# A two-layer decoder kernel: new order of the attention stages, self-attention mask by a minimum after the exponential, context values worked out in the linear-attention stage

## Chip, core and metric

The kernel runs on one core of one Trainium2 chip. The metric is device time in microseconds (us): the median of several executions, with the lowest and highest beside it. The engines named below are TensorE (PE; PEld is its weight load), VectorE (DVE), ScalarE (ACT), GpSimd (POOL) and SyncE (SP). SP and ACT can issue transfers (DMAs) from their own instruction rows; POOL can too.

## What is computed

A pre-layernorm decoder of two layers over x (16 sequences, 128 positions, width 256) and a context (16, 128, 192), all float32. Cut to what matters here:

```python
# layer 0
q = softmax(ln(x) @ Wq.T + bq, 64 wide, 16 heads), averaged over the heads
k, v = layernorm(ln(x) @ Wk.T + bk), layernorm(ln(x) @ Wv.T + bv)
x = x + q @ cumsum(k outer v) / sqrt(position + 1)              # linear attention, along axis 0 (16 long)
q, k, v = ln(x) @ Wq + bq, context @ Wk + bk, context @ Wv + bv   # cross attention, 16 heads of 16
x = x + softmax(q k.T / 4) v @ Wo + bo
x = x + one of 8 experts per token (256 -> 1024 -> 256, relu)     # chosen by a gate
# layer 1
q, k, v = split(ln(x) @ Wqkv.T + bqkv)                           # self attention, 16 heads of 16
x = x + softmax(q k.T / 4 where 0 <= i - j < 64, else 0) v @ Wout.T + bout
x = x + perceiver cross attention (4 heads of 64) and then an adapter chosen per sequence
```

## The kernel before

The program has five stages, each a function with one instruction row per engine, written out by hand, with semaphores between the engines and a barrier between the stages: `linear_attention` (0 to 156 us), `softmax_attention(k, 0)` which is the cross attention (156 to 343), `route` and `experts` (343 to 577), `softmax_attention(k, 1)` which is the self attention (577 to 780), and `perceiver` (780 to 1025). Each stage works on 16 tiles of 128 rows by 256 columns.

`pipeline(eng, tiles, lag, work)` makes a software pipeline: in step s, the code under `st.has(j)` handles tile s - j. The lag is the largest j, so that many more steps than tiles are run. The first steps are unrolled, then a loop of pairs of steps, then the last ones unrolled. What stands first in `work` is issued first, and an engine runs its row strictly in order: `wait_ge` holds up everything behind it on that engine, `after` is a `wait_ge` left out where the count is not positive, and `hold` adds an empty instruction after it.

In the linear stage (lag 4) a step holds, on PE: two transposes of the normalised tile xn into the bank p_xt (L534), the attention product of an older tile (gram times v, L541, into p_out), the q projection in two halves (bias row L523, matmuls L525), two transposes of q and k (L557), the k and v projection (L566, L569), and the gram product (L575, into p_out). ACT copies p_xt to xn_t (L392), centres and scales k and v (L399 to L406), takes the exponential of q (L408) and copies the turned q and k (L414, L415). DVE does the statistics, the sums and the masks, POOL the inverse roots, gains and the normalised probabilities. SP loads the weights of later stages during this stage: the lists of the cross attention's weights, and then w1 and w2 of the eight experts (L330, L331), 1 MB each. Afterwards it writes x back in the order of sequences (L339), from where the cross attention reads it.

In the two attention stages (lag 3) a step holds, on PE: q and k projections (L854), the value product of probabilities and v (L886) for the tile one step older, scores (L900) for the row maxima, the turning back of the value product (L909), the value projection (L916), transposes of the attention (L923) and of xn (L931), output projection (L943), the transpose of the maxima (L948), scores again, transposed (L955), and the subtraction of the maxima by a matmul (L961). In the cross attention the context tile is transposed too (L935, L936: 128 and 64 rows). In the self attention a mask (0 or a large negative number) is added to the scores by matmuls of 128x512 (L863), four before L900 and four before L955. ACT takes the exponentials (L715, four of 128x512 per tile), and copies v (L733), the turned attention (L739) and the transposed inputs (L745, L746). DVE adds the expert output (L798, self attention only), does the statistics (L802), the maxima (L782, four per tile), the division, and q with its bias (L790), and adds the output to x (L831). PSUM banks p_s0 to p_s3 hold both kinds of scores in turn.

## Time and profile before

| | |
|---|---|
| median of 3 runs | 1031.41 us (1030.73 to 1032.81) |
| the profiled execution | 1027.1 us |
| its span, first to last instruction | 1025.4 us |
| mean granted TensorE clock | 0.925 |
| PE busy | 871.5 us (85%) |
| PEld busy | 649.9 us (63%) |
| DVE busy | 556.6 us (54%) |
| ACT busy | 393.2 us (38%) |
| POOL busy | 287.2 us (28%) |

The busy shares are averages over five stages with different limits, so they are read stage by stage: in one stretch of a loop, an engine whose busy time nearly fills the stretch sets the pace there. A timeline lists the work of one engine in order of time, and in brackets the idle time before a piece of work with what ended it; the difference of two starts includes what lies between. Consecutive instructions of one line are put together with their count (an f32 matmul counts more than once). The profiled execution is 4.3 us below the median of the runs.

### The profile page before, as it was taken

The page shows a single profiled execution, that of the slowest core. Times are in us where ns is not written, and L with a number is a line of the kernel's source. Part 1 is how long each engine was busy: PE and PEld are TensorE (multiplying, and loading weights), DVE is VectorE, ACT ScalarE, POOL GpSimd, SP SyncE. Part 2 cuts the span into 40 slices and gives each one's busy share as a digit, 9 for nine tenths or more (in the row PEclk, how much of TensorE's full clock was granted, in tenths as well). Part 3 has the DMA queues.
Part 4 walks back from the last instruction along what each step waited for, and adds up shares of the span by engine and source line. Part 5 has one row for each costly group of instructions (what it writes and reads, how often), then busy time and mean ns, then how long its engine had stood idle before and what let it go on. Part 6 is the DMA issues. An engine that isn't in the chain of part 4 may idle for free. (4 is left out here: it accounts for less than half of the span.)

```text
span 1025.4 us, 22889 instructions
## 1 busy us (share of the span) xinstructions
PE 871.5 (85%) x7649; PEld 649.9 (63%) x7650; DVE 556.6 (54%) x1409; ACT 393.2 (38%) x1108; POOL 287.2 (28%) x454
## 2 busy tenths in 40 slices
PE   4888856999999734999999499999995599999985
PEld 2444424777777633999999367777773366666663
DVE  3999973555555532343433255545541467777753
ACT  1444431445444410212121033434332367776752
POOL 1666641111110342000000222111202454444321
PEclk9999975999999756999999799999998899999986
DMA  5796003000000011111112400000000000000000
GB/s 173 269 377 206 15 21 103 10 14 8 12 8 2 1 42 62 37 36 36 36 36 67 144 17 12 17 10 10 5 1 16 5 13 9 19 20 18 14 12 31
DMA packets 37873, 49.78 MB, mean 49 GB/s; under 512 B 4852, under 2 KB 32404, under 8 KB 37688
## 3 DMA queue, kind: packets, MB, share of 16 engines
q1 hardware_dynamic: 34312, 40.07, 11.8%
q0 software_dynamic: 2640, 7.21, 2.1%
q10 hardware_dynamic: 864, 1.76, 0.5%
q8 instruction: 33, 0.54, 0.2%
q14 instruction: 24, 0.20, 0.1%
HBM read 36.68 MB, written 12.33 MB: 48 GB/s over the span
## 5 line engine op out<-in xcount | busy, mean ns | idle before, releaser
L782 DVE TENSOR_REDUCE a_smax<-a_p_s 128x4 f32<-128x512 f32 x128 | 82.0, 683 | 53.5 <-PE a_p_s L900 53.5
L790 DVE TENSOR_SCALAR a_q_t<-a_p_q,constants,a_q_bias 128x128 f32<-128x128 f32 x128 | 43.8, 405 | 99.8 <-PE a_p_q L854 99.8
L715 ACT ACTIVATE a_prob<-a_p_s 128x512 f32<-128x512 f32 x128 | 66.1, 602 | 68.6 <-PE a_p_s L961 68.6
L1290 PEld LDWEIGHTS e_p_h<-e_xs_t,e_w_now 128*128 128x128 f32 x736 | 87.3, 195 | 2.0 <-issue 0.9
L1290 PE MATMUL e_p_h<-e_xs_t,e_w_now 128*128 128x128 f32 x736 | 87.5, 278 | 0.5 <-issue 0.5
L1276 PE MATMUL e_p_y<-w,e_hidden_t 128*128 x368 | 83.2, 379 | 0.0
L170 POOL TENSOR_SCALAR a_rstd<-a_mv 128x1 f32<-128x1 f32 x32 | 6.1, 189 | 250.9 <-DVE a_mv L805 250.9
L1276 PEld LDWEIGHTS e_p_y<-w,e_hidden_t 128*128 128x128 f32 x368 | 68.1, 190 | 8.6
L1212 ACT ACTIVATE e_hidden_t<-e_p_h,e_b_now 128x128 f32<-128x128 f32 x92 | 26.3, 369 | 112.1 <-PE e_p_h L1290 112.1
L1228 DVE TENSOR_SCALAR e_hidden_t<-e_p_h,e_b_now 128x128 f32<-128x128 f32 x92 | 25.9, 344 | 73.7 <-PE e_p_h L1290 73.7
L525 PE MATMUL l_p_q<-l_wq,l_xn_t 128*128 128x512 f32 x128 | 61.4, 603 | 0.0
L1194 POOL DMA_DIRECT2D experts_output<-e_y x23 | 12.5, 543 | 167.3 <-DVE e_y L1246 167.3
L1440 POOL TENSOR_TENSOR p_norm<-p_norm,constants 128x12 f32<-128x12 f32 x16 | 37.2, 2323 | 29.2 <-DVE p_norm L1628 29.2
L854 PE MATMUL a_p_kv<-a_in_t,attention_weights 128*128 128x128 f32 (+1 forms) x256 | 45.1, 303 | 0.0
L733 ACT COPY a_v<-a_p_kv 128x256 f32<-128x256 f32 x32 | 11.9, 373 | 83.9 <-PE a_p_kv L916 83.9
L943 PE MATMUL a_p_pv<-attention_weights,a_att_t 128*128 128x256 f32 x128 | 36.2, 405 | 5.6 <-ACT a_att_t L739 5.3
L854 PEld LDWEIGHTS a_p_kv<-a_in_t,attention_weights 128*128 128x128 f32 (+1 forms) x256 | 36.3, 198 | 6.1 <-issue 0.7
L854 PE MATMUL a_p_q<-a_in_t,attention_weights 128*128 128x128 f32 x256 | 38.9, 297 | 1.3 <-ACT a_in_t L746 0.8
L525 PEld LDWEIGHTS l_p_q<-l_wq,l_xn_t 128*128 128x128 f32 x128 | 24.9, 194 | 23.6 <-issue 21.2
L900 PEld LDWEIGHTS a_p_s<-a_k_t,a_q_t 32*128 32x128 f32 x1024 | 32.6, 190 | 10.9 <-issue 10.9
L900 PE MATMUL a_p_s<-a_k_t,a_q_t 32*128 32x128 f32 x1024 | 38.5, 287 | 0.8 <-issue 0.8
L886 PE MATMUL a_p_pv<-a_prob,a_v 128*32 128x128 f32 x1024 | 37.2, 276 | 1.7 <-ACT a_prob L715 1.7
(263 smaller groups left out, 2010.3 us busy)
## 6 DMA issues: line engine op xcount, KB each, us to landing
w<-in_w_w SPq DMA_DIRECT2D x16, 1024.0 KB, 13.0
tokens_by_expert<-l_zero SPq DMA_DIRECT2D x23, 128.0 KB, 3.3
e_xs<-tokens_by_expert SPq DMA_DIRECT2D x23, 128.0 KB, 2.0
experts_output<-e_y POOLq DMA_DIRECT2D x23, 128.0 KB, 2.0
x<-in_x_seq SPq DMA_DIRECT2D x4, 512.0 KB, 5.2
x_by_sequence<-x SPq DMA_DIRECT2D x16, 128.0 KB, 1.7
x<-x_by_sequence SPq DMA_DIRECT2D x4, 512.0 KB, 6.3
out<-p_result SPq DMA_DIRECT2D x16, 128.0 KB, 1.7
```

Source lines behind the costliest of these rows:

```text
L525: t = nc.tensor.matmul(o, xt[:, i, :], wq[:, i, c * 512:(c + 1) * 512], start=False, stop=i == KD - 1)
L715: nc.scalar.activation(prob[:, i, :], p_s[i][:], ACT.Exp).then_inc(exp_ready, 1)
L782: nc.vector.tensor_reduce(smax[:, i, 0:4], halves(p_s[i][:]), AX.X, ALU.max).then_inc(max_ready, 1)
L790: t = nc.vector.tensor_scalar(q_t[:, half, parity], p_q[:, half * P:(half + 1) * P], k.const("parity")[:, parity:parity + 1], q_bias[:, ha ...
L854: t = nc.tensor.matmul(o, wt[0:rows, i, at:at + P], in_t[0:rows, chunk, :], start=i == 0, stop=i == KD - 1)
L886: t = nc.tensor.matmul(p_pv[at:at + 32, h // 4 * P:(h // 4 + 1) * P], v1[:, h, :], prob[:, i, j * P:(j + 1) * P], start=True, stop=True)
L900: t = nc.tensor.matmul(p_s[i][:, j * P:(j + 1) * P], q_t[strip(i), half, parity, :], k_t[strip(i), half, :], start=cross, stop=True, skip_ ...
L943: t = nc.tensor.matmul(o, att_t[:, i, :], wo[:, i, :], start=i == 0, stop=i == KD - 1)
L1212: t = nc.scalar.activation(hidden_t[:, j, :], p_h[:, j * P:(j + 1) * P], ACT.Relu, bias=b1_now[:, st.slot(0), j:j + 1])
L1276: t = nc.tensor.matmul(p_y[:, 0:D], hidden_t[:, j, :], k.w2[:, bass.ds(e, 1), j, :].rearrange("p a n -> p (a n)"), start=False, stop=j == ...
L1290: t = nc.tensor.matmul(o, w1_now[:, s, i, j * P:(j + 1) * P], xs_t[:, i, :], start=i == 0, stop=i == KD - 1)
L1440: nc.gpsimd.tensor_tensor(norm[:], norm[:], k.const("root"), ALU.pow).then_inc(norm_steps, 1)
```

## The change

In the linear stage each step also takes one context tile (it does not depend on x): PE transposes it into the second half of p_xt, ACT copies it to `ctx_t`, and at the end of the step PE works out the context's values (ctx_t times Wv) into the first half of p_xt. ACT copies them to `values`. ACT issues three transfers per step: the load of the context tile for two steps later, and the stores of ctx_t (128 KB) and of the values with their column of ones (256 KB) to DRAM. The attention product goes to the head of the step. Wv of the cross attention is loaded by ACT's queue ahead of the loop instead of SP's.

In the attention stages the order is new, and the lag is 5 instead of 3. q, k and v have two buffers. In the cross attention SP loads ctx_t and the values from DRAM, and the transposes and the value projection are left out. Its first load of x covers one tile instead of four. In the self attention the second mask is left out; instead DVE takes, after the exponential, the minimum of each probability with a large number where it is kept and 0 where it is masked (`cap_masked`). The value product waits for that. POOL, and not DVE, adds the expert output.

PE's row in the loop of the linear stage, one step; the names are `l_p_*` for PSUM banks, `l_token` and `l_ctx_t` for the context tile before and after it is turned. Before:

```order
L534 MATMUL l_p_xt<-constants,l_xn 128x128 x2
L541 MATMUL l_p_out<-l_v,l_gram 128x256
L523 MATMUL l_p_q<-bias_rows,constants 128x512
L525 MATMUL l_p_q<-l_wq,l_xn_t 128x512 x2
L523 MATMUL l_p_q<-bias_rows,constants 128x512
L525 MATMUL l_p_q<-l_wq,l_xn_t 128x512 x2
L557 MATMUL l_p_qkt<-constants,l_qk 64x128 x2
L566 MATMUL l_p_kv<-bias_rows,constants 128x320
L569 MATMUL l_p_kv<-l_wkv,l_xn_t 128x320 x2
L575 MATMUL l_p_out<-l_qk_t 128x128
```

Now:

```order
L576 MATMUL l_p_xt<-constants,l_xn 128x128 x2
L578 MATMUL l_p_xt<-constants,l_token 128x128
L579 MATMUL l_p_xt<-constants,l_token 64x128
L559 MATMUL l_p_q<-bias_rows,constants 128x512
L561 MATMUL l_p_q<-l_wq,l_xn_t 128x512 x2
L559 MATMUL l_p_q<-bias_rows,constants 128x512
L561 MATMUL l_p_q<-l_wq,l_xn_t 128x512 x2
L596 MATMUL l_p_qkt<-constants,l_qk 64x128 x2
L605 MATMUL l_p_kv<-bias_rows,constants 128x320
L608 MATMUL l_p_kv<-l_wkv,l_xn_t 128x320 x2
L614 MATMUL l_p_out<-l_qk_t 128x128
L621 MATMUL l_p_xt<-attention_weights,l_ctx_t 128x256 x2
```

The attention product has left its place behind the transposes (it now stands ahead of them), and the two context transposes and the value matmuls (L621) have come in, the latter at the end.

ACT's row in the same stage, at the end of one step and the start of the next. Before:

```order
L414 COPY l_qk_t<-l_p_qkt 64x128
L415 ACTIVATE l_qk_t<-l_p_qkt,cols 64x128
L133 REGISTER_ALU
L133 COMPARE_AND_BRANCH
L392 COPY l_xn_t<-l_p_xt 128x256
L399 ACTIVATE l_qk<-l_p_kv,l_less_mean 128x64
L401 ACTIVATE l_v<-l_p_kv,l_less_mean 128x256
```

Now (of the unrolled steps):

```order
L442 COPY l_values<-l_p_xt 128x16x16
L446 DMA context_turned<-l_ctx_t 128x256
L448 DMA context_values<-l_values 128x512
L408 COPY l_xn_t<-l_p_xt 128x256
L410 COPY l_ctx_t<-l_p_xt 128x128
L411 COPY l_ctx_t<-l_p_xt 64x128
L413 DMA l_token<-in_ctx 128x192
```

Between two steps stand the copy of the values and two stores, and behind the first copy of a step two more copies and a load.

PE's row in the cross attention, from the value product's end on. Before:

```order
L900 MATMUL a_p_s<-a_k_t,a_q_t 128x128 x16
L909 MATMUL a_p_pv<-constants,a_pv_t 128x128 x4
L916 MATMUL a_p_kv<-attention_weights,a_in_t 128x256 x2
L923 MATMUL a_p_q<-constants,a_att 128x128 x2
L928 REGISTER_ALU
L931 MATMUL a_p_in<-constants,a_xn 128x128 x2
L934 ISA
L935 MATMUL a_p_in<-constants,a_token 128x128
L936 MATMUL a_p_in<-constants,a_token 64x128
L943 MATMUL a_p_pv<-attention_weights,a_att_t 128x256 x2
L947 REGISTER_ALU
L948 MATMUL a_p_q<-constants,a_smax 128x128
```

Now, the step's head and its end (`a_ctx_t` is read from DRAM):

```order
L928 MATMUL a_p_in<-constants,a_att 128x128 x2
L945 MATMUL a_p_kv<-a_ctx_t,attention_weights 128x128 x4
L953 MATMUL a_p_pv<-attention_weights,a_att_t 128x256 x2
L969 MATMUL a_p_s<-a_k_t,a_q_t 128x128 x16
...
L1003 MATMUL a_p_q<-a_in_t,attention_weights 128x128 x4
L1008 REGISTER_ALU
L1013 MATMUL a_p_in<-constants,a_xn 128x128 x2
L1020 MATMUL a_p_pv<-constants,a_pv_t 128x128 x4
L1025 REGISTER_ALU
L1030 MATMUL a_p_kv<-constants,a_smax 128x128
L1036 MATMUL a_p_s<-a_q_t,a_k_t 128x256 x8
L1044 MATMUL a_p_s<-a_smax_t,a_less 128x128 x16
```

The transposes of the attention and the key and output projections moved to the head of the step; L916, L935 and L936 are gone.

PE's row in the self attention, the second half of a step. Before:

```order
L923 MATMUL a_p_q<-constants,a_att 128x128 x2
L931 MATMUL a_p_in<-constants,a_xn 128x128 x2
L943 MATMUL a_p_pv<-attention_weights,a_att_t 128x256 x2
L947 REGISTER_ALU
L948 MATMUL a_p_q<-constants,a_smax 128x128
L863 MATMUL a_p_s<-constants 128x512 x4
L955 MATMUL a_p_s<-a_q_t,a_k_t 128x256 x8
L961 MATMUL a_p_s<-a_smax_t,a_less 128x128 x16
```

Now:

```order
L969 MATMUL a_p_s<-a_k_t,a_q_t 128x128 x16
L978 MATMUL a_p_kv<-attention_weights,a_in_t 128x256 x2
L993 MATMUL a_p_pv<-a_prob,a_v 32x128 x16
L1003 MATMUL a_p_q<-a_in_t,attention_weights 128x128 x4
L1013 MATMUL a_p_in<-constants,a_xn 128x128 x2
L1020 MATMUL a_p_pv<-constants,a_pv_t 128x128 x4
L1025 REGISTER_ALU
L1030 MATMUL a_p_kv<-constants,a_smax 128x128
L1036 MATMUL a_p_s<-a_q_t,a_k_t 128x256 x8
L1044 MATMUL a_p_s<-a_smax_t,a_less 128x128 x16
```

The masks ahead of the second scores are gone, and the value projection stands ahead of the value product.

DVE's row in the self attention, one step. Before (from q on):

```order
L790 TENSOR_SCALAR a_q_t<-a_p_q,constants,a_q_bias 128x128 x4
L797 ISA
L798 ISA
L798 TENSOR_TENSOR x<-a_moe,x 128x256
L157 REGISTER_ALU
L802 BN_STATS a_stats<-x 128x6
L805 BN_AGGR a_mv<-a_stats 128x2
L779 REGISTER_ALU
L782 TENSOR_REDUCE a_smax<-a_p_s 128x4
L812 RECIPROCAL a_rsum<-a_p_pv 128x16
L157 REGISTER_ALU
L815 TENSOR_TENSOR a_att<-a_p_pv,a_rsum 128x256
```

Now:

```order
L691 TENSOR_TENSOR a_prob<-a_prob,constants 128x512 x4
L859 TENSOR_TENSOR x<-a_p_pv,x 128x256
L868 BN_STATS a_stats<-x 128x6
L871 BN_AGGR a_mv<-a_stats 128x2
L848 TENSOR_REDUCE a_smax<-a_p_s 128x4 x4
L879 RECIPROCAL a_rsum<-a_p_pv 128x16
L882 TENSOR_TENSOR a_att<-a_p_pv,a_rsum 128x256
L889 TENSOR_SCALAR a_xn<-x,a_mv,a_rstd 128x256
L897 TENSOR_SCALAR a_q_t<-a_p_q,constants,a_q_bias 128x128 x4
```

The four minima (L691) stand at the head, the x add behind them, q at the end; the expert output's add is gone.

The core of the diff:

```diff
+    k.ctx_t_dram = nc.dram_tensor("context_turned", (B, P, KD, P), F32).ap()
+    k.values_dram = nc.dram_tensor("context_values", (B, P, H, 32), F32).ap()
...
+            act.dma_start(k.wa[:, 2, 0, :], w["xv"][0:P, :]).then_inc(xv_loaded, 16)
+            act.dma_start(k.wa[0:C - P, 2, 1, :], w["xv"][P:C, :]).then_inc(xv_loaded, 16)
+            for slot in range(2):
+                act.dma_start(token[:, slot, :], k.ctx_tok[slot]).then_inc(token_loaded[slot], 16)
...
+                    n, s = st.n(1), st.slot(1)
                     act.wait_ge(xt_ready, n + 1)
                     after(act, kv_ready, n - 1)
-                    nc.scalar.copy(xn_t[:, st.slot(1), :], p_xt[:, 0:D]).then_inc(xt_copied, 1)
+                    nc.scalar.copy(xn_t[:, s, :], p_xt[:, 0:D])
+                    after(act, kept[s], 32 * st.use(1))
+                    nc.scalar.copy(ctx_t[:, s, 0, :], p_xt[:, D:D + P])
+                    nc.scalar.copy(ctx_t[0:C - P, s, 1, :], p_xt[0:C - P, D + P:2 * D]).then_inc(xt_copied, 1)
+                    if not isinstance(st.pair, int) or n + 2 <= N:
+                        act.dma_start(token[:, s, :], k.ctx_tok[bass.ds(n + 2, 1)].rearrange("a s c -> (a s) c")
+                                      ).then_inc(token_loaded[s], 16)
...
+                if st.has(1):
+                    n, s = st.n(1), st.slot(1)
+                    act.wait_ge(values_ready, n + 1)
+                    nc.scalar.copy(values[:, s, :, 0:HD], p_xt[:, 0:D].rearrange("p (h c) -> p h c", c=HD)).then_inc(
+                        values_copied, 1)
+                    act.wait_ge(values_copied, n + 1)
+                    act.nop(nofuse=True)
+                    act.dma_start(k.ctx_t_dram[bass.ds(n, 1)].rearrange("a p c d -> (a p) c d"), ctx_t[:, s]).then_inc(
+                        kept[s], 16)
+                    act.dma_start(k.values_dram[bass.ds(n, 1)].rearrange("a p h c -> (a p) h c"), values[:, s]
+                                  ).then_inc(kept[s], 16)
...
+                    pe.wait_ge(token_loaded[s], 16 * (st.use(1) + 1))
+                    after(pe, values_copied, n)
+                    for c in range(KD):
+                        nc.tensor.transpose(p_xt[:, c * P:(c + 1) * P], xn[:, s, c * P:(c + 1) * P],
+                                            k.const("ident"))
+                    nc.tensor.transpose(p_xt[:, D:D + P], token[:, s, 0:P], k.const("ident"))
+                    nc.tensor.transpose(p_xt[0:C - P, D + P:2 * D], token[:, s, P:C], k.const("ident")).then_inc(
+                        xt_ready, 1)
...
+                if st.has(1):
+                    n, s = st.n(1), st.slot(1)
+                    if st.starts(1):
+                        pe.wait_ge(xv_loaded, 32)
+                    for i, rows in enumerate((P, C - P)):
+                        t = nc.tensor.matmul(p_xt[:, 0:D], ctx_t[0:rows, s, i, :], k.wa[0:rows, 2, i, :], start=i == 0,
+                                             stop=i == KD - 1)
+                    t.then_inc(values_ready, 1)
...
+        def cap_masked(i):
+
+            return nc.vector.tensor_tensor(halves(prob[:, i, :]), halves(prob[:, i, :]),
+                                           k.const("cap").unsqueeze(1).to_broadcast([P, 4, P]), ALU.min)
...
+                for a, b, loaded in ((0, 1, x_head), (1, 4, x_second), (4, 8, x_loaded), (8, 12, x_loaded),
+                                     (12, 16, x_loaded)):
+                    sp.dma_start(k.x[:, a:b, :], k.x1_dram.rearrange("(s n) d -> s n d", n=N)[:, a:b, :]
+                                 ).then_inc(loaded, 16)
...
+                    sp.wait_ge(k_ready, n - 1)
+                    sp.dma_start(ctx_t[:, s], k.ctx_t_dram[bass.ds(n, 1)].rearrange("a p c d -> (a p) c d")).then_inc(
+                        ctx_loaded[s], 16)
+                if st.has(2):
+                    n, s = st.n(2), st.slot(2)
+                    after(sp, pv_ready, n - 1)
+                    sp.dma_start(v1[:, s], k.values_dram[bass.ds(n, 1)].rearrange("a p h c -> (a p) h c")).then_inc(
+                        values_loaded[s], 16)
...
+                if not cross and st.has(4):
+                    n = st.n(4)
+                    for i in range(STRIPS):
+                        dve.wait_ge(exp_ready, STRIPS * n + i + 1)
+                        cap_masked(i).then_inc(prob_masked, 1)
+                if st.has(5):
+                    n = st.n(5)
+                    dve.wait_ge(o_ready, n + 1)
+                    dve.wait_ge(x_biased, n + 1)
...
-                    if not cross:
-                        masked("window_t")
...
+                    for i in range(STRIPS):
+                        hold(pe, exp_ready if cross else prob_masked, STRIPS * n + i + 1)
+                        for j in range(4):
+                            h = 8 * (j // 2) + 2 * i + j % 2
+                            at = 32 * (h % 4)
+                            t = nc.tensor.matmul(p_pv[at:at + 32, h // 4 * P:(h // 4 + 1) * P],
+                                                 v1[:, s, h, :], prob[:, i, j * P:(j + 1) * P],
+                                                 start=True, stop=True)
```

## Rows read from the trace of the kernel before

**Rows 1.** Windows, three loops: stretch, length, busy (instructions) by engine, clock, DMA, GB/s

```profile
36.05:130.90 94.85, 79.29 (x276) 42.20 (x276) 92.15 (x181) 40.43 (x97) 60.28 (x85) 1.00 0.63 222
...
179.04:324.76 145.72, 145.37 (x2063) 113.83 (x2059) 79.44 (x193) 68.86 (x168) 19.33 (x40) 1.00 0.03 9
...
599.70:760.71 161.01, 157.44 (x2146) 118.10 (x2142) 84.68 (x206) 63.64 (x154) 31.04 (x52) 1.00 0.03 10
```

**Rows 2.** Timeline of PE, linear attention: start, us, work [idle before <- releaser]

```profile
22.49 0.39 PE L523 MATMUL l_p_q<-bias_rows,constants 128*128 128x512 bf16 x1 [0.47 <-ACT l_xn_t L392]
...
36.58 0.38 PE L523 MATMUL l_p_q<-bias_rows,constants 128*128 128x512 bf16 x1
...
60.26 0.38 PE L523 MATMUL l_p_q<-bias_rows,constants 128*128 128x512 bf16 x1
...
65.21 0.38 PE L557 MATMUL l_p_qkt<-constants,l_qk 128*64 128x128 f32 x2 [0.93 <-DVE l_qk L493]
...
66.64 0.38 PE L575 MATMUL l_p_out<-l_qk_t 128*128 128x128 f32 x2
...
131.44 0.38 PE L523 MATMUL l_p_q<-bias_rows,constants 128*128 128x512 bf16 x1
```

**Rows 3.** Timeline of PE, one step of the cross attention

```profile
262.26 1.16 PE L854 MATMUL a_p_q<-a_in_t,attention_weights 128*128 128x128 f32 x8
...
267.49 1.22 PE L916 MATMUL a_p_kv<-attention_weights,a_in_t 128*128 128x256 f32 x4
...
268.64 0.44 PE L923 MATMUL a_p_q<-constants,a_att 128*128 128x128 f32 x2
...
269.13 0.27 PE L935 MATMUL a_p_in<-constants,a_token 128*128 128x128 f32 x1
...
269.54 1.13 PE L943 MATMUL a_p_pv<-attention_weights,a_att_t 128*128 128x256 f32 x4
...
272.68 1.16 PE L854 MATMUL a_p_q<-a_in_t,attention_weights 128*128 128x128 f32 x8
```

**Rows 4.** Timeline of PE, one step of the self attention

```profile
668.69 1.16 PE L854 MATMUL a_p_q<-a_in_t,attention_weights 128*128 128x128 f32 x8
...
676.16 1.13 PE L943 MATMUL a_p_pv<-attention_weights,a_att_t 128*128 128x256 f32 x4 [0.24 <-ACT a_att_t L739]
...
677.24 1.03 PE L863 MATMUL a_p_s<-constants 128*128 128x512 bf16 x4
...
678.19 1.15 PE L955 MATMUL a_p_s<-a_q_t,a_k_t 32*128 32x256 f32 x16
...
680.16 1.16 PE L854 MATMUL a_p_q<-a_in_t,attention_weights 128*128 128x128 f32 x8
```

**Rows 5.** Timelines of DVE and ACT, cross attention

```profile
160.65 0.43 DVE L802 BATCH_NORM_STATS2 a_stats<-x 128x6 f32<-128x256 f32 x1 [0.67 <-DMA x<-x_by_sequence]
...
262.35 2.06 ACT L715 ACTIVATE a_prob<-a_p_s 128x512 f32<-128x512 f32 x4 [1.68 <-PE a_p_s L961]
...
268.75 0.37 ACT L733 COPY a_v<-a_p_kv 128x256 f32<-128x256 f32 x1 [2.16 <-PE a_p_kv L916]
...
269.55 0.48 ACT L745 COPY a_in_t<-a_p_in 128x384 f32<-128x384 f32 x1
...
269.93 0.26 ACT L746 COPY a_in_t<-a_p_in 64x128 f32<-64x128 f32 x1
```

**Rows 6.** Single lines, DMA issues on SP: ns minimum/median/maximum, first and last start

```profile
L330 SPq DMA_DIRECT2D w<-in_w_w x8: 434/4304/6290, 32.9 to 66.3; - x8
...
L664 SPq DMA_DIRECT2D a_token<-in_ctx x14: 332/333/352, 164.0 to 300.9; - x14
```

**Rows 7.** Single line, VectorE in the perceiver: the same columns

```profile
L1553 DVE TENSOR_TENSOR p_prob<-p_prob,p_rsum x32: 691/693/887, 818.4 to 994.6; 128x512 f32<-128x512 f32 x32
```

**Rows 8.** Windows, the stretch of the expert weights' stream

```profile
33.00:60.00 27.00, 22.09 (x81) 12.29 (x82) 26.23 (x52) 11.92 (x28) 17.00 (x24) 1.00 1.01 354
...
60.00:87.00 27.00, 23.01 (x79) 12.13 (x79) 25.97 (x54) 10.79 (x27) 18.34 (x26) 1.00 1.06 370
```

More of the change, by code:

```diff
@@ L817, in work @@
                         att_ready, 1)
-                if st.has(2):
-                    for i in range(1, STRIPS):
-                        largest(i)
                 if st.has(0):
@@ new lines, in work @@
+                if st.has(2):
+                    n, s = st.n(2), st.slot(2)
+                    if cross:
+                        pe.wait_ge(ctx_loaded[s], 16 * (st.use(2) + 1))
+                    else:
+                        pe.wait_ge(in_copied, n + 1)
+                        after(pe, v_copied, n)
+                    after(pe, k_copied, n)
+                    after(pe, m_copied, n - 1)
+                    for c in range(KD):
+                        o = p_kv[:, D + c * P:D + (c + 1) * P]
+                        for i in range(KD):
+                            rows = C - P if cross and i else P
+                            key_in = ctx_t[0:rows, s, i, :] if cross else in_t[:, i, :]
+                            t = nc.tensor.matmul(o, wk[0:rows, i, c * P:(c + 1) * P], key_in, start=i == 0,
+                                                 stop=i == KD - 1)
+                    t.then_inc(k_ready, 1)
@@ new lines, in work @@
+                if st.has(5):
+                    n = st.n(5)
+                    pe.wait_ge(att_t_copied, n + 1)
+                    o = p_pv[:, 0:D]
+                    for i in range(KD):
+                        t = nc.tensor.matmul(o, att_t[:, i, :], wo[:, i, :], start=i == 0, stop=i == KD - 1)
+                    t.then_inc(o_ready, 1)
+                if st.has(3):
+                    n, s = st.n(3), st.slot(3)
+                    if not cross:
+                        for i in range(STRIPS):
+                            after(pe, exp_ready, STRIPS * (n - 1) + i + 1)
+                            nc.tensor.matmul(halves(p_s[i][:]), k.const16("ident"), k.const16("window").unsqueeze(
+                                1).to_broadcast([P, 4, P]), start=True, stop=False, skip_group_check=True)
@@ L926, in work @@
[L926 to L937 removed]
+                    pe.wait_ge(max_ready, STRIPS * (n + 1))
@@ new lines, in work @@
+                    if st.has(2):
+                        pe.wait_ge(k_copied, st.n(2) + 1)
+                        if not cross:
+                            pe.wait_ge(v_copied, st.n(2) + 1)
+                    nc.tensor.transpose(p_kv[:, D:D + P], smax[:].rearrange("p a b -> p (a b)"),
+                                        k.const("ident")).then_inc(m_ready, 1)
+                    pe.nop(nofuse=True)
+                    s = st.slot(3)
+                    for half in range(2):
+                        for i in range(STRIPS):
+                            nc.tensor.matmul(p_s[i][:, half * 2 * P:(half + 1) * 2 * P], k_t[strip(i), s, half, :],
+                                             q_t[strip(i), s, half].rearrange("p a b -> p (a b)"),
+                                             start=half == 0, stop=False, skip_group_check=True)
```

327 lines of the change are left out of this document (152 added, 175 removed).

## Prediction

> **What bounds the kernel now.** I read the busy table first, where TensorE (PE) is the only engine near the span, then cut the trace at the five stages and took, for each stage that the change touches, a long stretch of its loop [rows 1]. The reader should compare each engine's busy time with the length of the stretch. In the cross attention PE is busy 145.37 of 145.72 us and in the self attention 157.44 of 161.01: there a step lasts as long as PE's instructions, and one taken away shortens it. In the linear attention it is VectorE (DVE) with 92.15 of 94.85 us, while PE has 79.29 and ScalarE (ACT) 40.43. So matmuls moved from the cross attention to the linear one leave a loop in which PE counts and enter one in which it did not. The question is whether they come free there.
>
> The timelines give the periods. Linear: from 36.58 to 131.44 are 12 steps [rows 2], 7.90 us each. Cross: from the q projection at 262.26 to the next at 272.68 [rows 3], 10.42 us. Self: from 668.69 to 680.16 [rows 4], 11.47 us. In all three the granted clock is 1.00, the level of 2.4 GHz [rows 1]; I forecast no change of it.
>
> **Cross attention: gain.** Per step the value projection (L916) leaves PE's row: start to start 268.64 - 267.49 = 1.15 us. The two token transposes (L935, L936) go too: 269.54 - 269.13 = 0.41 [rows 3]. That is 1.56 of 10.42, leaving 8.86. Sixteen tiles make 25.0. This asks that PE stays dense. Its four exponentials (2.06 us, waiting for PE alone, [rows 5]) now start at the step's head beside transposes, key projection (q's twin, some 1.2 to 1.6) and output projection (269.54 row: 1.13), together about 2.9, before scores overwrite their banks; the four maxima and the score copies had half of DVE's time free (79.44 of 145.72). ACT loses the value copy (0.37) and one token copy. The one thin place is the maxima: by my count of the new order they end some 0.1 us before PE asks for them. The lag grows from 3 to 5, so two more steps fill and drain the pipeline, but each holds only the matmuls of the tiles in it; counting those steps out I find 0.4 us lost. At the head, x's first load shrinks from 512 KB to 128; DVE waited 0.67 for it [rows 5], and the first matmul no longer waits for token work (0.41): up to 1 gained. I take **-25**, bounds -18 (half a microsecond per step lost again at the thin place, in most steps) and -27.
>
> The keys' input and values are read back from DRAM by SP's queue, 384 KB per step. The same queue's token load was issued in 0.33 us [rows 6] and the DMA share of this loop is 0.03 [rows 1]; two steps ahead, this is hidden. If it were not, PE would wait for it in every step.
>
> **Self attention: gain.** The second mask (L863 ahead of L955) leaves: 678.19 - 677.24 = 0.95 per step [rows 4], 15.2 in sixteen. In its place DVE takes four minima of 128x512 with both inputs in SBUF, of which this trace has the like elsewhere at 0.69 us (32 products of that shape, [rows 7]); 4 x 0.69 = 2.8 per step, on a DVE that is busy 84.68 of 161.01, 6.0 of 11.47 per step; with the expert output's add (128x256, some 0.4 like the statistics of that size, [rows 5]) gone to GpSimd it has about 8.4 of 10.5. Behind the minima on DVE stand the x add, the statistics and the maxima; PE waits for the minima in the value product. The exponentials end about 2.5 us into the step and the last minimum 0.9 later; PE gets to the value product after transposes, projections, mask, scores and values, some 5.5. So 2 us of cover. GpSimd is busy 31.04 of 161.01, and takes the add in its stride. In the drain no other work covers the minima: of the last tile about 1.0 is seen. Two more fill steps cost about 1, the add on GpSimd 0.3 at the head. The wait of the output projection for the turned attention (0.24, [rows 4]) may stay or go. **-13**, bounds -8 and -16.
>
> **Linear attention: loss.** Before, a step ran through DVE. After it, a second loop goes through PE and ACT, because the values are worked out last into the bank that the next step's transposes need. I add it up. From PE's q bias matmul to its gram product, less its wait: 66.64 - 60.26 - 0.93 = 5.45, and the gram product 0.2 [rows 2]. Then the value matmuls, the same forms as L916: 1.22 until ACT starts 0.04 after their end [rows 3, 5]. The copy of the values: 0.37 [rows 5]. Then two things side by side: PE's four transposes, 0.65 (of the six in 269.54 - 268.64 = 0.90, [rows 3], two thirds) plus a start, and ACT's wait for its own copy and two DMA issues, 2 x 0.33 [rows 6] and some 0.15; either way 0.85. Then ACT's three copies, 0.70 (two took 270.19 - 269.55 = 0.64 in the cross attention, [rows 5]), and PE begins again 0.05 later. Sum 5.65 + 1.26 + 0.37 + 0.85 + 0.70 + 0.05 = **8.88** per step, against 7.90. DVE's loop (7.7 busy) no longer ends last. The attention product, now ahead of the transposes, waits for DVE's masked gram of the step before, which has long come. So the added PE work is not free: it closes a loop through ACT.
>
> Twelve steps of 0.98 more are 11.8. In the first steps DVE did not yet bind: from 22.49 to 36.58 two steps took 14.1 [rows 2], which become about 17.3, and the step ahead of them grows by 2.8: +6. The last waits of DVE shrink by about 0.8. **+17**. Were the copies and the issues better overlapped (8.5 per step) it is +12, with 9.2 it is +21.
>
> **Sum.** -25 - 13 + 17 = -21 us. Routing, experts and perceiver are not touched. The profiled execution took 1027.1 us (span 1025.4), so 1006 like it; that execution stands 4.3 below the median of the runs, 1031.4, which gives **1010**.
>
> **What the sum hangs on: ACT as a DMA queue.** While ACT issues its three transfers per step (token, turned context, values), SP streams the expert weights: issues from 32.9 us on, and until 87 the DMA share is 1.01 to 1.06 [rows 6, 8]. In this stretch an issue on SP took 4.30 us in the median and up to 6.29, against 0.33 with an idle DMA [rows 6]. No row shows an ACT issue in it. Both ends: 0.33 each, as in the sum, or 4.3 each. I take 0.33, since the long issues stand in the row of the queue that is itself full with 1 MB transfers, and ACT puts 480 KB per 8.9 us (54 GB/s) into a queue of its own.
>
> The Trainium skill, "DMA: Bandwidth & Descriptors", section "Queues, rings and completion order", says that SP and ACT each own a row with a ring of its own on each of the 16 DMA engines, and section "Issuing engines are not separate DMA queues" that transfers from several engines interleave on these same 16 and that only the sequencer's time is saved. By that ACT's issues stay short and only their landing stretches; the sum would stay at 1010, and the rivals A and B would fall. The trace has neither confirmed nor denied it: [rows 6] show SP's ring alone.
>
> **Rivals.** A: ACT's issues stall moderately, 1 us more each. A step grows by 3, to 11.9; over the 54 us until 87 that loses 54 x (1 - 8.9/11.9) = 13.6 us: 1024. For it: a full DMA [rows 8]; against it: a separate queue. The same time comes out if the stores land so late that ACT waits for a free slot before its context copy.
> B, the slower side: ACT's issues stall as SP's do, 4.3 each. A step is then 8.9 + 3 x 4.3 = 21.8, the stretch holds 2.5 steps where 6.1 would go, and 3.6 x 8.9 = 32 us are lost: 1042. The case turns slower than before once 21 us are lost, at steps of 14.6, which is 1.9 us of stall in each issue. For it: [rows 6]; against it: as for A.
> C: PE does not stay dense in the attention stages, through the maxima in cross (0.1 us of cover) and DVE's longer row in self; half a microsecond a step in 28 steps gives back 14: 1024. If the mask's matmuls only turn into a wait for the minima (the change not doing what it says in the self attention), 13 are given back: 1023. Against both: DVE's busy share after is 0.6 in cross and 0.8 in self.
>
> **How the numbers follow.** Forecast (1002 to 1017) 0.60, A 0.18 (1017 to 1029), C 0.10 (1017 to 1027), B 0.09 (above 1033.5), and 0.03 that A, or A with C, ends within 0.2% of before, some 2.1 us, which is about what a measurement of this kernel can tell from no change. Faster 0.88, same 0.03, slower 0.09. Likeliest 1010. The range 1002 to 1025 leaves out B, the case of no change and the upper ends of A and C: 2 in 10. It takes in the bounds of the three terms (the best ones together pass below it by a little).
>
> **What would show it.** Linear: the distance between q bias rows in the loop near 8.9, with PE's transposes behind ACT's values copy; the first value product after the gram; steps between 33 and 87 us as long as those after 90, or, if A or B holds, longer, with ACT's DMA issues well above 0.33. Cross: 8.86 between key projections and PE busy above 98% of the loop; a gap before the transpose of the maxima would be C. Self: 10.5, the minima at 0.69, no wait for DVE ahead of the value product. The prediction is wrong if an ACT issue costs several times 0.33, if the linear step is nearer to 8 (ACT's work overlapping PE's) or beyond 9.5, or if a step in either attention stage stands more than 0.3 above its sum.

## The result, and the profile after

The changed kernel takes 1022.12 us in the median of 8 runs (1014.33 to 1029.55), against 1030.7 for the kernel before. The ratio is **0.9898** with a 95% interval of 0.9867 to 0.993, so 10.5 us less, where 21 were forecast. The ratio goes by the means and leaves out the one run of the eight, 1029.55 us, that counts as slow; the medians lie 8.6 us apart. The forecast of 1010 is 12 us off; the time lies in the upper part of the range. The changed kernel was run once more beside the experiments:

> The changed kernel itself, for comparison with the three others on the same chip: a ratio near 0.990 to before, about 1020, and a scatter between its runs of about 10 us, wider than that of before.

Measured: 0.9884 (0.9854 to 0.9914), 1018.1 us (1016.8 to 1026.6).

First the stages. The bounds are two rows of VectorE (DVE) in each attention stage: its first operation (q_bias) and its last add to x. Timeline of DVE, changed kernel:

```profile
182.80 0.16 DVE L826 TENSOR_TENSOR a_q_bias<-cols,constants 128x4 f32<-128x4 f32 x1 [3.18 <-PEq L151]
...
348.05 0.42 DVE L859 TENSOR_TENSOR x<-a_p_pv,x 128x256 f32<-128x256 f32 x1 [3.32 <-PE a_p_pv L953]
...
584.53 0.16 DVE L826 TENSOR_TENSOR a_q_bias<-cols,constants 128x4 f32<-128x4 f32 x1 [5.44 <-PEq L151]
...
775.11 0.42 DVE L859 TENSOR_TENSOR x<-a_p_pv,x 128x256 f32<-128x256 f32 x1 [2.77 <-PE a_p_pv L953]
```

| stage | before, us | after, us | difference | forecast |
|---|---|---|---|---|
| linear attention, to 182.8 | 156.3 | 182.8 | +26.5 | +17 |
| cross attention | 186.4 | 165.7 | -20.7 | -25 |
| route and experts | 234.4 | 236.1 | +1.7 | 0 |
| self attention | 202.7 | 191.0 | -11.7 | -13 |
| perceiver | 245.6 | 245.1 | -0.5 | 0 |

These add up to -4.8 us between the two profiled executions (spans 1025.4 and 1020.6). That is less than the runs show, since the profiled execution of before was 4 us faster than its median, and that of the changed kernel stands at its median. The pattern is what counts: both gains came, a little short, and the loss is half as large again as forecast. The windows of the three loops, beside [rows 1]:

```profile
46.86:158.66 111.80, 96.51 (x349) 51.53 (x349) 94.54 (x180) 48.55 (x133) 60.10 (x83) 0.98 0.61 216
...
216.88:324.64 107.76, 107.67 (x1697) 89.31 (x1693) 67.08 (x164) 48.81 (x120) 15.72 (x32) 1.00 0.14 43
...
616.77:752.38 135.61, 133.62 (x1941) 106.55 (x1937) 104.76 (x230) 56.46 (x143) 35.27 (x56) 1.00 0.04 11
```

Cross: PE is busy 107.67 of 107.76 us, 12 steps, 8.98 each. Self: 133.62 of 135.61, 13 steps, 10.43 each. There PE stayed dense, as forecast. Linear: 12 steps took 111.80, and now *no* engine fills the stretch; PE is busy 96.51, DVE 94.54, ACT 48.55. That is what a loop through several engines looks like. Its step in the timeline of PE: the starts of the transposes of q and k (L596, beside the L557 row in [rows 2]), and of the bias row of the q projection (L559) with the pause ahead of it:

```profile
46.86 0.39 PE L559 MATMUL l_p_q<-bias_rows,constants 128*128 128x512 bf16 x1 [1.02 <-ACT l_ctx_t L411]
...
50.73 0.38 PE L596 MATMUL l_p_qkt<-constants,l_qk 128*64 128x128 f32 x2
...
52.16 0.39 PE L614 MATMUL l_p_out<-l_qk_t 128*128 128x128 f32 x2
...
59.63 0.38 PE L596 MATMUL l_p_qkt<-constants,l_qk 128*64 128x128 f32 x2
...
77.86 0.38 PE L596 MATMUL l_p_qkt<-constants,l_qk 128*64 128x128 f32 x2
...
87.29 0.38 PE L596 MATMUL l_p_qkt<-constants,l_qk 128*64 128x128 f32 x2
...
96.35 0.38 PE L596 MATMUL l_p_qkt<-constants,l_qk 128*64 128x128 f32 x2
...
129.39 0.39 PE L559 MATMUL l_p_q<-bias_rows,constants 128*128 128x512 bf16 x1 [1.10 <-ACT l_ctx_t L411]
...
133.26 0.38 PE L596 MATMUL l_p_qkt<-constants,l_qk 128*64 128x128 f32 x2
...
138.81 0.61 PE L559 MATMUL l_p_q<-bias_rows,constants 128*128 128x512 bf16 x1 [1.55 <-ACT l_ctx_t L411]
...
139.20 3.35 PE L561 MATMUL l_p_q<-l_wq,l_xn_t 128*128 128x512 f32 x4
...
144.33 0.38 PE L596 MATMUL l_p_qkt<-constants,l_qk 128*64 128x128 f32 x2
```

Unrolled, a step takes 59.63 - 50.73 = 8.90 us: the forecast said 8.88. In the loop of pairs it takes 9.43 (77.86 to 87.29) and 9.06 in turn, 9.24 in the mean. And one step, from 133.26 to 144.33, took 11.07: behind a pause of 1.55 us the first half of the q projection took 3.35 us instead of 1.88, which is PE at the lower of its two clock levels (1.2 GHz) for most of it: the granted clock from 139.20 to 142.55 is 0.56. Two of the first steps show the same (26.09 and 36.50, 3.58 and 3.51 us), beside the first tile; the kernel before had it in its first tile alone.

Why the loop's steps are longer than the unrolled ones stands in ACT's timeline, first of an unrolled step, then of the two steps of a pair in the loop (ACTq is ACT's own issuing):

```profile
53.64 0.37 ACT L442 COPY l_values<-l_p_xt 128x256 f32<-128x256 f32 x1 [1.88 <-PE l_p_xt L621]
...
54.09 0.34 ACTq L446 DMA_DIRECT2D context_turned<-l_ctx_t  x1
...
54.46 0.46 ACTq L448 DMA_DIRECT2D context_values<-l_values  x1
...
55.01 0.37 ACT L408 COPY l_xn_t<-l_p_xt 128x256 f32<-128x256 f32 x1 [0.99 <-PE l_p_xt L579]
...
73.24 0.37 ACT L408 COPY l_xn_t<-l_p_xt 128x256 f32<-128x256 f32 x1 [1.17 <-PE l_p_xt L579]
...
80.77 0.37 ACT L442 COPY l_values<-l_p_xt 128x256 f32<-128x256 f32 x1 [1.88 <-PE l_p_xt L621]
...
81.34 0.34 ACTq L446 DMA_DIRECT2D context_turned<-l_ctx_t  x1
...
81.83 0.34 ACTq L448 DMA_DIRECT2D context_values<-l_values  x1
...
82.60 0.37 ACT L408 COPY l_xn_t<-l_p_xt 128x256 f32<-128x256 f32 x1 [1.46 <-PE l_p_xt L579]
```

From the end of the values' copy to the next copy pass 55.01 - 54.01 = 1.00 us unrolled. In the loop it is 1.17 in one step of a pair and 82.60 - 81.14 = 1.46 in the other. The issues are about as short in all three. In the loop, register instructions stand ahead of each store, which make its address from the loop's count; with them come 0.17 us. The other 0.3 stand only where a pair ends: there ACT's own compare and branch of the loop (L133, from 82.2 to 82.4 us) lie between the second store and the next copy. The views of single lines count the stores and their register instructions (ns, minimum/median/maximum):

```profile
L446 ACTq DMA_DIRECT2D context_turned<-l_ctx_t x16: 335/338/362, 24.2 to 165.9; - x16
...
L446 ACTq FUSED_REGOPS  x10: 37/37/43, 72.1 to 156.7; - x10
...
L448 ACTq DMA_DIRECT2D context_values<-l_values x16: 338/342/636, 24.6 to 166.3; - x16
...
L413 ACTq DMA_DIRECT2D l_token<-in_ctx x15: 335/361/1790, 13.7 to 149.0; - x15
...
L337 SPq DMA_DIRECT2D w<-in_w_w x8: 434/4450/7109, 33.3 to 70.9; - x8
```

Ten of the sixteen steps have such register work. The same rows settle rival B and the first form of A: ACT's issues took 0.34 to 0.36 us in the median (one of 1.79, at 35.5 us), those between 33 and 78 us included, while SP's took 4.45 there and up to 7.11. The rule of the Trainium skill weighed in the prediction ("DMA: Bandwidth & Descriptors", "Queues, rings and completion order": SP and ACT have rings of their own) agrees with this trace: 0.34 beside 4.45.

### The profile page after: what moved, and what is told of

It is laid out like the page before. It is cut to its first block and busy times, and to the rows that moved or that the text cites. A ratio compares the mean times of both kernels' runs of the same rounds, so it can differ in the third digit from the quotient of the medians.

```text
span 1020.6 us, 23039 instructions
## 1 busy us (share of the span) xinstructions
PE 865.2 (85%) x7585; PEld 650.9 (64%) x7586; DVE 591.1 (58%) x1457; ACT 387.7 (38%) x1124; POOL 301.9 (30%) x471
## 5 line engine op out<-in xcount | busy, mean ns | idle before, releaser
L777 ACT ACTIVATE a_prob<-a_p_s 128x512 f32<-128x512 f32 x128 | 70.3, 612 | 53.8 <-PE a_p_s L1044 53.8
L848 DVE TENSOR_REDUCE a_smax<-a_p_s 128x4 f32<-128x512 f32 x128 | 79.5, 683 | 17.0 <-PE a_p_s L969 16.8
L561 PE MATMUL l_p_q<-l_wq,l_xn_t 128*128 128x512 f32 x128 | 66.6, 646 | 0.0
L801 ACT COPY a_pv_t<-a_p_pv 128x512 f32<-128x512 f32 x32 | 18.7, 585 | 95.8 <-PE a_p_pv L993 95.8
L691 DVE TENSOR_TENSOR a_prob<-a_prob,constants 128x512 f32<-128x512 f32 x64 | 40.7, 688 | 9.4 <-ACT a_prob L777 9.4
L859 DVE TENSOR_TENSOR x<-a_p_pv,x 128x256 f32<-128x256 f32 (+1 forms) x32 | 13.5, 421 | 49.7 <-PE a_p_pv L953 49.7
```

Of the source, the lines that this page charges most:

```text
L561: t = nc.tensor.matmul(o, xt[:, i, :], wq[:, i, c * 512:(c + 1) * 512], start=False, stop=i == KD - 1)
L691: return nc.vector.tensor_tensor(halves(prob[:, i, :]), halves(prob[:, i, :]), k.const("cap").unsqueeze(1).to_broadcast([P, 4, P]), ALU.min)
L777: nc.scalar.activation(prob[:, i, :], p_s[i][:], ACT.Exp).then_inc(exp_ready, 1)
L848: nc.vector.tensor_reduce(smax[:, i, 0:4], halves(p_s[i][:]), AX.X, ALU.max).then_inc(max_ready, 1)
```

## Experiments

All ratios are to the kernel before, run beside each kernel on the same chip.

**The linear stage alone.** `linear_attention` of the changed kernel in the kernel before; in the cross attention only the count of a wait changes.

```diff
...
-                pe.wait_ge(k.loaded["wa0"], 16 * 6)
+                pe.wait_ge(k.loaded["wa0"], 16 * 4)
```

> The kernel before with the changed linear stage alone: the context tile is turned, its values are worked out and stored, and nobody reads them, since the cross attention works them out again as before. The trace of the changed kernel puts the linear stage at 182.8 us against 156.2. Theory 1 (the loss is the linear stage's own): about 26 us slower than before, 1057, with the same steps of 9.05 and 9.43 in the loop. Rival (part of the loss is made later, by stores still under way or by the later start of the cross attention's loads): only the forecast's 17 us, 1048.

Measured: 1.0223 (1.0186 to 1.026), 1054.2 us, 23 more. The linear stage ends at 181.5 us in the profile, 25 later than before, the loop has the same steps of 9.05 and 9.43 and one of 11.15, and all later stages last as before (186.0, 234.4, 202.4, 245.7). The loss is the linear stage's own; the number lies between the two guesses, nearer to the first.

**The self attention alone.** The new function for layer 1, the old one for layer 0.

```diff
-        softmax_attention(k, 1)
+        softmax_attention_new(k, 1)
...
```

> The kernel before with the new order and the minima in the self attention alone. The forecast said 13 us faster, the trace of the changed kernel shows 11.7 between the stages' starts (202.7 to 191.0). Theory: 11 to 13 us faster than before, 1018 to 1020, steps of 10.43. Rival (the self stage gains only because an earlier stage was changed too, or gives back in the perceiver): less than 8 us.

Measured: 0.9877 (0.9847 to 0.9907), 1018.2 us, 12.7 less (9.6 to 15.8). In the profile the stage took 192.7 us, 10.0 less than before. The self attention's term of the sum (-13, bounds -8 and -16) holds. It also means that the cross and linear parts together made the kernel no faster: with 23 lost in the linear stage and 12.7 gained here, the 10.5 of the whole leave some 21 for the cross attention, as the stages say (-20.7).

**The stores behind the exponential.** Both stores of a tile move from the step's end into the next step.

```diff
                     nc.scalar.activation(qexp[:], qexp[:], ACT.Exp).then_inc(exp_ready, 1)
+                if st.has(2):
+                    n, s = st.n(2), st.slot(2)
+                    act.wait_ge(values_copied, n + 1)
+                    act.nop(nofuse=True)
+                    act.dma_start(k.ctx_t_dram[bass.ds(n, 1)].rearrange("a p c d -> (a p) c d"), ctx_t[:, s]).then_inc(
...
```

> The changed kernel with one move: ACT issues its two stores of a step not right behind the copy of the values but in the next step, behind the exponential of q, where ACT waits anyway. Theory A (ACT's issues and the register instructions of the loop end last before the copy of xn_t): the step falls from 9.24 to about 8.9 in the loop, some 4 us, to 1018. Theory B (PE's four transposes end last there): the step stays, 1022. If the half-clock stretches come from the length of PE's pause, they become fewer under A, for 2 to 4 us more.

Measured: 0.9856 (0.9819 to 0.9892), 1016.0 us. The steps in the loop fell to 8.71 and 8.80: theory A, the issues with their register work were what ended last. But one step took 12.67 us. The timelines of ACT and PE:

```profile
51.90 0.37 ACT L408 COPY l_xn_t<-l_p_xt 128x256 f32<-128x256 f32 x1 [0.81 <-PE l_p_xt L581]
...
54.43 0.27 ACT L410 COPY l_ctx_t<-l_p_xt 128x128 f32<-128x128 f32 x1 [2.15 <-DMA context_values<-l_values]
...
54.91 0.43 PE L561 MATMUL l_p_q<-bias_rows,constants 128*128 128x512 bf16 x1 [3.04 <-ACT l_ctx_t L411]
...
55.14 3.57 PE L563 MATMUL l_p_q<-l_wq,l_xn_t 128*128 128x512 f32 x4
```

ACT waited 2.15 us for a store of the values to land, since in this order less than a step lies between the store and the next use of its slot; PE then paused 3.04 us and took 3.57 us, at half clock for most of it, for what takes 1.88 otherwise. This is the second form of rival A (a landing that is late while the weights stream). In the loop of the changed kernel itself ACT never waited for a landing.

**The values in the pause.** One step later, behind the transposes, in the free half of another bank; copied by ACT behind its three copies, the stores behind the exponential.

```diff
                         xt_ready, 1)
+                if st.has(2):
...
+                        t = nc.tensor.matmul(p_qkt[:, D:2 * D], ctx_t[0:rows, s, i, :], k.wa[0:rows, 2, i, :],
...
-                        t = nc.tensor.matmul(p_xt[:, 0:D], ctx_t[0:rows, s, i, :], k.wa[0:rows, 2, i, :], start=i == 0,
```

> The changed kernel with the value matmuls moved: not last in the step, but one step later, right behind the four transposes, into the other half of the bank of the turned q and k; there PE waits for ACT's copies anyway (1.1 to 1.5 us). The stores stand behind the exponential of q. The same work is done in all. Theory 1 (the order makes the loss: a loop through PE and ACT): the step falls to what DVE sets, 7.9 to 8.2, so some 13 to 16 us in the loop and ramp, and no half-clock stretches in the loop: about 1005. Theory 2 (the added work itself makes it, wherever it stands): the step stays at 8.8 or more and the time within 5 us of the changed kernel's 1022.

Measured: **0.9702** (0.967 to 0.9734), 1001.0 us. The step is 8.20 or 8.30, no step behind the first tile is at half clock, the stage ends at 161.8. The work is the same to the last matmul; the places of the value matmuls, of their copy and of the stores changed. The stores' place alone had brought the steps to 8.71 and 8.80 (above), so the rest is the matmuls' and the copy's. So the loss is one of order, theory 1.

**The attention product, back behind the transposes,** in the changed kernel and in the one just shown:

```diff
-                if st.has(4):
...
-                    nc.tensor.matmul(p_out[:, 0:D], gram[:], v[:, s, :], start=True, stop=True).then_inc(att_ready, 1)
                 if st.has(1):
...
+                if st.has(4):
...
+                    nc.tensor.matmul(p_out[:, 0:D], gram[:], v[:, s, :], start=True, stop=True).then_inc(att_ready, 1)
```

> The changed kernel with the attention product back behind the transposes, where it stood before, and all else as changed. The product (0.6 us) then fills part of PE's pause ahead of the q projection, and the wait for the copy of the values, 0.55, is open. Theory A (what ends last is ACT's row: copy of the values, two issues, three copies): the step stays at 9.0 to 9.4, since the transposes and not the product are waited for, and the time stays within 3 us of the changed kernel. Theory B (the product delays the transposes): about 0.3 to 0.6 us per step less, 4 to 8 us. If the pause's length drops the clock, two shorter pauses leave fewer half-clock stretches, for 2 to 5 us less and less scatter.

> The kernel with the values in the pause (0.9702 of before), and the attention product back behind the transposes. Ahead of the product PE waited 0.38 to 0.47 us per step for DVE's masked gram, with the transposes queued behind that wait. Theory (that wait is on the loop through DVE, since the transposes stand behind it): the step falls from 8.25 to about 7.95, 3 to 4 us, to 997. Rival (DVE sets the step anyway): no change, 1001.

Measured: 0.9905 (0.987 to 0.9939) in the changed kernel, steps of 9.04 and 9.42 as there: theory A, in that loop the product's place decides nothing. With the values in the pause it is **0.9653** (0.9635 to 0.9671), 995.9 us, the fastest but for one that cannot be told from it (below). One step of it, timeline of PE:

```profile
67.14 0.38 PE L616 MATMUL l_p_qkt<-constants,l_qk 128*64 128x128 f32 x2
...
68.89 0.44 PE L579 MATMUL l_p_xt<-constants,l_xn 128*128 128x128 f32 x2
...
69.61 0.70 PE L588 MATMUL l_p_out<-l_v,l_gram 128*128 128x256 f32 x2
...
70.15 1.22 PE L596 MATMUL l_p_qkt<-attention_weights,l_ctx_t 128*128 128x256 f32 x4
...
71.30 0.39 PE L567 MATMUL l_p_q<-bias_rows,constants 128*128 128x512 bf16 x1
...
75.17 0.38 PE L616 MATMUL l_p_qkt<-constants,l_qk 128*64 128x128 f32 x2
```

The step lasts 8.03 us, with 7.86 in turn, which is about the 7.90 of the kernel before, and none of PE's rows in it waits for another engine. Transposes, product and value matmuls fill what was the pause, so the 1.56 us of PE work per step that left the cross attention come almost free here: from 59 to 123 us PE is now busy 63.48 of 64.00 us, and DVE 61.92. The stage ends at 158.7 us, 2.4 later than before. There "product first" did cost 0.3 us per step: ahead of it PE waited 0.38 to 0.47 for DVE, with the transposes queued behind.

**Four idle transposes in the pause.**

```diff
+                    for c in range(4):
+                        nc.tensor.transpose(p_qkt[:, D + c % 2 * P:D + (c % 2 + 1) * P], xn[:, s, c % 2 * P:(c % 2 + 1) * P],
...
```

> The changed kernel with four more transposes of 128x128 in each linear step (0.45 us), behind the four that it has, into the unused half of the bank of the turned q and k, read by nobody. PE's pause ahead of the q projection is filled by them in part; the copies that it waits for are no later. Theory (the falls of the granted clock come with the pause): no q projection of the loop at half clock (3.4 to 3.6 us where 1.88 is usual), some 3 to 6 us less than the changed kernel and less scatter. Rival (the falls come anyway): the same time as the changed kernel, or up to 0.4 us per step more if the transposes are in the way.

Measured: 0.9861 (0.983 to 0.9891), 1016.2 us, beside 0.9884 (0.9854 to 0.9914) for the changed kernel in the same series. In the profile no step behind the first tile is at half clock, and the linear stage is 4.2 us shorter (178.1 for 182.3) with the same steps of 9.04 and 9.42. But the intervals overlap, the scatter stayed (1011.8 to 1021.6), and two profiles without filler show no such step either: the kernel with the product second, without gain in the median, and the kernel without minima (below), whose linear stage is that of the changed kernel to the last instruction and ends at 178.6 us. Inconclusive: half-clock steps come in some executions of this loop and not in others.

**No minima.** The mask after the exponential is left out; the value product waits for the exponentials.

```diff
-                        dve.wait_ge(exp_ready, STRIPS * n + i + 1)
-                        cap_masked(i).then_inc(prob_masked, 1)
+                        pass
...
-                        hold(pe, exp_ready if cross else prob_masked, STRIPS * n + i + 1)
+                        hold(pe, exp_ready, STRIPS * n + i + 1)
```

> The changed kernel without the four minima of the self attention: the masked probabilities are left in the values and sums, and the value product waits for the exponentials alone. What it tells is whether the minima (4 x 0.69 us on DVE per tile) are hidden, as the forecast says (2 us of cover, 1 us seen in the drain). Theory (hidden): the self attention's stage stays at 190 to 191 us, the steps at 10.43, and the whole within 2 us of the changed kernel. Rival (they hold up the value product or the maxima): steps below 10.3 and 3 us or more less.

Measured: 0.9897 (0.9857 to 0.9937), as the changed kernel; steps of 10.43 as with them, the stage 189.8 us for 191.0. The minima are hidden in the loop. In the drain PE's wait ahead of the last value product is 0.56 us and not 1.08.

**Fillers around the start of the cross attention.** `fill` makes transposes of the identity.

```diff
+                if st.has(3) and not st.has(1):
+                    fill(24 if st.has(2) else 12)
...
+            if cross:
+                for c in range(20):
+                    nc.tensor.transpose(p_q[:, 0:P], k.const("ident"), k.const("ident"))
```

> The fastest kernel so far (values in the pause, product second, 0.9653 of before) with transposes of the identity that nobody reads in PE's idle times at the end of the linear stage (24, 12 and 24 of 0.11 us) and ahead of the cross attention's first tile (20). Theory (the cross attention's first 10 to 15 us run at the granted clock of 0.50 because PE has been idle in the stretch before): the clock of its first steps is higher, and the cross stage falls from 161.5 by 2 to 5 us. Rival (PE is idle at the barrier between the stages whatever stands around it, so the clock has fallen again by then): no change, or 1 us more for the fillers at 0.22 us each.

Measured: 0.9663 (0.9628 to 0.9698), 995.3 us: no change against 0.9653. Windows of the first heavy matmuls, without and with the fillers (the clock is the third number from the end):

```profile
163.00:168.00 5.00, 3.64 (x12) 2.75 (x13) 2.25 (x6) 0.69 (x3) 2.59 (x7) 0.50 0.82 275
...
168.00:173.00 5.00, 5.00 (x51) 4.29 (x50) 2.70 (x8) 1.31 (x5) 2.13 (x5) 0.73 0.35 94
```

```profile
163.00:168.00 5.00, 4.76 (x36) 4.04 (x34) 2.25 (x6) 1.00 (x3) 2.61 (x7) 1.00 0.82 288
...
168.00:173.00 5.00, 3.92 (x50) 3.04 (x48) 3.98 (x10) 1.03 (x4) 2.31 (x5) 1.00 0.59 165
```

The clock did rise, from 0.50 to 1.00: the theory of the cause holds. The stage stayed at 161.5 all the same. The second q projection starts only 1.4 us earlier, since PE then waits 1.01 us for DVE's q ahead of the first scores, a wait that was not there without the fillers, and still 1.22 (before them 1.25) for DVE's maxima. And at the other end the clock fell sooner: the last value product took 2.05 us instead of 1.19.

## Why the forecast missed, step by step

**The whole.** 1022 lies inside the range that was given, 1002 to 1025, but beyond the forecast's own part of it, which ended at 1017. It lies where rivals A and C were set, and neither came. That the range holds it is owed to its width, not to the sum.

**What bounds the kernel** was read rightly: PE stayed dense in both attention stages, and the linear stage got slower through a loop over PE and ACT that the sum named.

**Self attention, -13:** measured -11.7 between the stages and -12.7 alone. The step came out at 10.43 for the expected 10.5, the minima at 0.69 (64 of them), and they are hidden. Timeline of PE and view of the line:

```profile
678.33 1.10 PE L993 MATMUL a_p_pv<-a_prob,a_v 128*32 128x128 f32 x32
...
684.67 1.13 PE L953 MATMUL a_p_pv<-attention_weights,a_att_t 128*128 128x256 f32 x4 [0.16 <-ACT a_att_t L785]
```

```profile
L691 DVE TENSOR_TENSOR a_prob<-a_prob,constants x64: 683/686/694, 611.8 to 767.9; 128x512 f32<-128x512 f32 x64
```

The wait for the turned attention (0.24 in [rows 4]) shrank to 0.16. DVE's statistics of the first tile came 0.8 us later in the stage than before (7.63 for 6.79), where 0.3 was counted for the add on GpSimd.

**Cross attention, -25:** the mechanism held, and the size was reached at best: over the nine profiles with the new cross attention the stage takes 161.5 to 165.7 us, 24.9 to 20.7 less than before. The fastest kernel has the one, the changed kernel the other. The difference lies at both ends, where the clock rises later and falls earlier. Timeline of PE, changed kernel (q projections, the last value product) and the fastest:

```profile
191.68 2.07 PE L1003 MATMUL a_p_q<-a_in_t,attention_weights 128*128 128x128 f32 x8
...
198.72 1.84 PE L1003 MATMUL a_p_q<-a_in_t,attention_weights 128*128 128x128 f32 x8
...
225.74 1.16 PE L1003 MATMUL a_p_q<-a_in_t,attention_weights 128*128 128x128 f32 x8
...
234.59 1.16 PE L1003 MATMUL a_p_q<-a_in_t,attention_weights 128*128 128x128 f32 x8
...
340.14 2.04 PE L993 MATMUL a_p_pv<-a_prob,a_v 128*32 128x128 f32 x32 [0.56 <-issue]
```

```profile
167.58 2.07 PE L1015 MATMUL a_p_q<-a_in_t,attention_weights 128*128 128x128 f32 x8
...
172.90 1.16 PE L1015 MATMUL a_p_q<-a_in_t,attention_weights 128*128 128x128 f32 x8
```

The second q projection came 7.04 us after the first, and 5.32 in the faster kernel; the last value product took 2.04 and not 1.19 (granted clock 0.51 from 340 to 345 us). In between the step is 8.85 to 8.86, as summed, where it is unrolled (but for one of 9.30 in the fill), and 8.95 to 9.3 in the loop of pairs. The thin place at the maxima did not open in the loop; PE waited there once, in the fill, for 0.56 us.

**Linear attention, +17: the step that failed**, by 9.5 us, and in it two terms. One is "PE's four transposes ... and ACT's wait for its own copy and two DMA issues ...; either way 0.85": it measured 1.00 unrolled, 1.17 in one step of a pair and 1.46 in the other. The sum had nothing for the register instructions of a store whose address depends on the loop's count, which no row of ACT had shown, and nothing for the end of the loop, though its branch stands in ACT's row of before too. The twelve steps of the window above, the half-clock one put at its usual length, took 9.18 us in the mean and not 8.88: 3.5 us. The bounds of the term (8.5 to 9.2 a step) were too narrow, too, with 9.24 in the loop of pairs. And the agreement of the unrolled step with 8.88 is partly luck: from the q bias to the gram product pass 52.16 - 46.86 = 5.30 us and not 5.45, which makes up for the 0.15 that the other term was short.

The second is a sentence in the first part: "I forecast no change of it", the clock. Three steps behind the first tile ran part of their q projection at half clock in this profile. The one in the loop lasted 11.07 us where its likes take 9.42. The two of the first steps lasted 21.00 us (25.86 to 46.86) where the profile without minima, with the same linear stage and none of them at half clock, has 17.39 (26.87 to 44.26). Together these are 5.3 us. Another 0.5 us came ahead of the first q projection, which began at 15.67 us for 15.13 before. With the loop's 3.5 these are 9.3 of the 9.5.

With the linear stage's 9.5, 4.3 us in the cross attention, 1.3 in the self attention and 1.7 in the route, whose first 10 us ran at 0.50 where before they had 0.65, less 0.5 in the perceiver, these make the 16 us by which the two profiles (-4.8) miss the sum (-21).

Why the clock falls is shown for the cross attention's head, where PE stood idle between the stages and the fillers raised the clock. For the linear loop it stays open. A longer pause of 0.9 to 1.6 us stands in every step, and one of 3.04 us (stores behind the exponential) was followed by half clock, too. But four profiles have this same linear stage with these same pauses, and behind the first tile they show 3, 3, 1 and 0 steps at half clock. And PE's idle time is not new: it was 94.85 - 79.29 = 15.56 us in twelve steps before [rows 1], in two shorter waits a step, and is 111.80 - 96.51 = 15.29 now. So the pause alone does not decide it.

**The rivals.** A and B fell with ACT's issues at 0.34 and no wait for a landing. C fell: PE was busy 107.67 of 107.76 us in the cross attention's loop and 133.62 of 135.61 in the self attention's. No rival was written for what happened: a loop step that grows by its register and branch instructions, and a clock that falls in some steps.

## To carry to other kernels

Work moved to an engine with idle time is free only where that idle time is: place it in the pause, not at the end of the step, and ask which later instruction then waits for it. A loop in which no engine is full in the windows was here a chain through several engines, and order alone shortened it (from 9.24 to 7.9 us a step with the same work). Count the issuing of a DMA with its register instructions where the address depends on a loop, count the loop's own branch, and put the issues where the engine waits anyway.

## Not expected

A pause in PE's row of 1.0 to 1.5 us was sometimes followed by 3 to 4 us at the lower clock, and the same pause mostly was not. And a higher clock at the head of a stage, made by fillers, gave nothing back in the end: 0.50 to 1.00 in the first windows, 161.5 us before and after, as one wait at the head passed to DVE and the clock fell earlier in the drain.
